# A state-space layer kernel: another order of the same operations on TensorE, ScalarE and VectorE

### What is the reference?

```python
x = x + block(rmsnorm(x, norm_w))
# block:
xb, z = split(x @ in_w.T)                   # 512 channels each
xb = silu(conv4(xb) + cb)                   # causal depthwise convolution, 4 taps
delta, Bm, Cm = split(xb @ xp_w.T)          # 16 + 16 + 16 columns
delta = softplus(delta @ dtw.T + dtb)       # the step size of each channel
dA = exp(delta * -exp(a_log))               # per token, channel and state
mi = delta * Bm * xb
v = 0.6 * v + mi                            # over the tokens
h = dA * h + v
y = (sum over states of h * Cm) + dp * xb
out = (y * silu(z)) @ ow.T
```

### What does the change do?

The operations stay the same; where they stand in the lists of each engine changes. In the ring of PSUM jobs the transpose of chunk c+2 (`xt`) now comes ahead of the two step projections (`dt`) of chunk c+1. On TensorE `x_proj` and `x_transpose` move to slot 2, `dt_proj` to slot 3, the output projection to slots 3 and 4, the x projections from slots 6 and 7 to slots 5 and 6, and `n_sum` of tiles 2, 3 and 0 between the halves of slots 4, 8 and 12. On ScalarE `seed(2)` comes before `dbc_copy`, `xnT_scale` before `softplus_in`, the first four exponentials of tile 1 before `z_silu`, and the copies of `xb` before the second half of tile 2's exponentials. On VectorE `softplus_sum` moves from slot 6 to 5 and `residual` from 4 to 6.

```diff
--- before.py
+++ after.py
@@ -99,7 +99,7 @@
     return divmod(u, NB)
 
 
-JOBS_IN = {"z": 0, "xp": 2, "dt": 3, "xt": 5, "x": 6, "conv": 8, "u": 10}
+JOBS_IN = {"z": 0, "xp": 2, "xt": 3, "dt": 4, "x": 6, "conv": 8, "u": 10}
 FRONT_0 = {"xt": 0, "x": 1, "conv": 3, "xp": 5, "dt": 6, "u": 8}
 FRONT_1 = {"xt": 12, "x": 13, "conv": 15}
 FRONT = 17
@@ -112,7 +112,7 @@
     if k == 1 and kind in FRONT_1:
         return FRONT_1[kind] + i
     m = k - {"z": 0, "xp": 1, "dt": 1, "u": 1, "xt": 2, "x": 2, "conv": 2}[kind]
-    gone = 5 if m == GC - 2 and kind == "u" or m == GC - 1 else 0
+    gone = 5 if m == GC - 2 and kind == "u" or m == GC - 1 else 1 if m == GC - 2 and kind == "dt" else 0
     return FRONT + JOBS * m + JOBS_IN[kind] + i - gone
 
 
@@ -608,41 +608,43 @@
                 square(2, 2)
                 x_norm(2, 2)
 
-            items = [("own", z_silu(0)),
+            items = [("own", exps(1, 0, 4)),
+                     ("own", z_silu(0)),
                      ("own", z_silu(1)),
                      ("front", xc_silu),
                      ("own", exp_ln),
-                     ("own", exps(1, 0, 10)),
+                     ("own", exps(1, 4, 10)),
+                     ("back", seed(2)),
                      ("front", dbc_copy),
                      ("own", exps(1, 10, N)),
-                     ("back", seed(2)),
+                     ("pre", xnT_scale),
                      ("own", set_next_diag),
                      ("front", softplus_in),
-                     ("pre", xnT_scale),
                      ("own", exps(2, 0, 8)),
                      ("front", softplus_ln),
                      ("back", seed(3)),
-                     ("own", exps(2, 8, N)),
                      ("pre", halo_front),
                      ("pre", xb_copy(0)),
+                     ("own", exps(2, 8, N)),
                      ("pre", xb_copy(1)),
                      ("pre", halo_keep),
                      ("own", keep_xc),
-                     ("own", exps(3, 0, 4)),
+                     ("own", exps(3, 0, 8)),
                      ("pre", conv_out(0)),
                      ("own", seed(0)),
-                     ("own", exps(3, 4, N)),
+                     ("own", exps(3, 8, N)),
                      ("pre", conv_out(1)),
                      ("front", ut_copy(0)),
+                     ("front", exps(0, 0, 4)),
                      ("front", ut_copy(1)),
-                     ("front", exps(0, 0, 4)),
+                     ("front", exps(0, 4, 8)),
                      ("front", ut_copy(2)),
                      ("own", seed(1)),
-                     ("front", exps(0, 4, 8)),
+                     ("front", exps(0, 8, 12)),
                      ("front", ut_copy(3)),
-                     ("front", exps(0, 8, 12)),
+                     ("front", exps(0, 12, 14)),
                      ("front", mid_copy),
-                     ("front", exps(0, 12, N)),
+                     ("front", exps(0, 14, N)),
                      ("far", square),
                      ("far", x_norm)]
 
@@ -880,36 +882,36 @@
 
             amid = [(0, "own", z_part(0, 0)),
                     (1, "own", z_part(1, 0)),
-                    (2, "late", out_proj(0, 0)),
-                    (3, "front", x_proj(0)),
-                    (6, "pre", x_part(0, 0)),
-                    (7, "pre", x_part(1, 0)),
-                    (8, "pre", conv(1, 0)),
+                    (2, "front", x_proj(0)),
+                    (3, "late", out_proj(0, 0)),
+                    (4, "back", n_sum(2)),
+                    (5, "pre", x_part(0, 0)),
+                    (6, "pre", x_part(1, 0)),
+                    (7, "pre", conv(0, 0)),
+                    (8, "back", n_sum(3)),
                     (9, "pre", conv(2, 0)),
-                    (10, "pre", conv(3, 0))]
+                    (10, "pre", conv(3, 0)),
+                    (12, "own", n_sum(0))]
 
             items = [(0, "own", z_part(0, 1)),
                      (0, "back", n_sum(1)),
                      (1, "own", z_part(1, 1)),
-                     (2, "late", out_proj(0, 1)),
-                     (2, "late", out_proj(1, 0)),
-                     (2, "late", out_proj(1, 1)),
-                     (3, "front", x_proj(1)),
-                     (4, "back", n_sum(2)),
-                     (4, "front", dt_proj),
-                     (5, "pre", x_transpose),
-                     (6, "pre", x_part(0, 1)),
-                     (7, "pre", x_part(1, 1)),
-                     (7, "pre", conv(0, 0)),
+                     (2, "front", x_proj(1)),
+                     (2, "pre", x_transpose),
+                     (3, "late", out_proj(0, 1)),
+                     (3, "front", dt_proj),
+                     (4, "late", out_proj(1, 0)),
+                     (4, "late", out_proj(1, 1)),
+                     (5, "pre", x_part(0, 1)),
+                     (6, "pre", x_part(1, 1)),
                      (7, "pre", conv(0, 1)),
+                     (8, "pre", conv(1, 0)),
                      (8, "pre", conv(1, 1)),
-                     (8, "back", n_sum(3)),
                      (9, "pre", conv(2, 1)),
                      (9, "front", b_transpose),
                      (10, "pre", conv(3, 1)),
                      (11, "front", u_block(0)),
                      (12, "front", u_block(1)),
-                     (12, "own", n_sum(0)),
                      (13, "front", u_block(2)),
                      (14, "front", u_block(3)),
                      (15, "front", mid_state)]
@@ -1072,9 +1074,9 @@
 
             items = [(1, "back", gate(1)),
                      (3, "own", zero_carry),
-                     (4, "late", residual),
                      (5, "back", gate(2)),
-                     (6, "front", softplus_sum),
+                     (5, "front", softplus_sum),
+                     (6, "late", residual),
                      (7, "front", correction),
                      (8, "front", step_size),
                      (9, "back", gate(3)),
```

### Where does the old version spend its time?

One profiled execution on the slowest core, in us unless ns is written; L12 is line 12 of the kernel. 1 busy time (PEld: TensorE's weight loads), 2 busy tenths in 40 slices (PEclk: granted clock), 3 DMA queues, 4 the chain that ended last, 5 costly groups with the idle time before them and its releaser, 6 DMA issues. The chain is left out here.

```text
span 2782.9 us, 35571 instructions
## 1 busy us (share of the span) xinstructions
PE 2403.8 (86%) x10344; PEld 1326.9 (48%) x10344; DVE 1899.4 (68%) x3026; ACT 1772.1 (64%) x3962; POOL 1979.1 (71%) x1039
## 2 busy tenths in 40 slices
PE   6989989899999999989989899999999884529994
PEld 3444444444444444444444444444444433516662
DVE  1777777777777777767767777777777894563222
ACT  5777767777777777767767777777777761302213
POOL 0688877887877887777777788887877893016773
PEclk8999999999999999989989999999999976559997
DMA  4588778888888888878878878888878898404546
GB/s 133 92 147 143 136 138 145 150 147 145 146 145 145 146 148 160 153 138 155 148 142 144 148 137 148 146 147 146 148 143 146 149 163 187 167 15 88 99 102 151
DMA packets 294127, 388.04 MB, mean 139 GB/s; under 512 B 16800, under 2 KB 206496, under 8 KB 293984
## 3 DMA queue, kind: packets, MB, share of 16 engines
q0 software_dynamic: 215120, 255.89, 60.5%
q1 hardware_dynamic: 77344, 130.65, 13.7%
q10 hardware_dynamic: 1584, 0.54, 0.1%
HBM read 122.26 MB, written 34.08 MB: 56 GB/s over the span
## 5 line engine op out<-in xcount | busy, mean ns | idle before, releaser
L1123 POOL TENSOR_TENSOR da<-da,cb 128x1024 f32<-128x1024 f32 x512 | 1425.6, 2784 | 417.6 <-DVE first L1027 255.7
L1022 DVE TENSOR_TENSOR_SCAN da<-da,pv 128x512 f32<-128x512 f32 x1024 | 1194.0, 1208 | 17.7
L577 ACT ACTIVATE da<-dl,rate 128x256 f32<-128x256 f32 x2048 | 851.0, 497 | 173.2 <-PE pY L841 167.0
L813 PE MATMUL pv<-mv,ut 64*128 64x256 f32 x4096 | 792.3, 467 | 29.2 <-DVE da L1022 13.1
L813 PEld LDWEIGHTS pv<-mv,ut 64*128 64x128 f32 x4096 | 338.8, 202 | 479.3 <-issue 271.2
L1016 DVE TENSOR_TENSOR pv<-pv,first 128x16 f32<-128x16 f32 x512 | 91.6, 179 | 374.0 <-PE pv L813 365.3
L687 PE MATMUL pp<-xnT,w_in 128*128 128x256 f32 x1024 | 327.3, 448 | 21.4 <-ACT xnT L453 21.4
L718 PE MATMUL pp<-xb,wdiag 128*128 128x256 f32 x1024 | 284.0, 407 | 37.2 <-ACT xb L461 36.9
L841 PE MATMUL pY<-da,ident 128*128 128x256 f32 x512 | 163.4, 448 | 125.1 <-ACT pY L414 75.1
L687 PEld LDWEIGHTS pp<-xnT,w_in 128*128 128x128 f32 x1024 | 197.1, 214 | 143.2 <-issue 80.7
L718 PEld LDWEIGHTS pp<-xb,wdiag 128*128 128x128 f32 x1024 | 181.2, 193 | 127.0 <-issue 62.4
(11 more groups left out here) (163 smaller groups left out, 2683.5 us busy)
## 6 DMA issues: line engine op xcount, KB each, us to landing
da<-da POOLq DMA_DIRECT2D x128, 1024.0 KB, 8.8
cb<-c_rows SPq DMA_DIRECT2D x128, 512.0 KB, 5.9
da<-da POOLq DMA_DIRECT2D x128, 512.0 KB, 5.5
da<-da POOLq DMA_DIRECT2D x128, 256.0 KB, 8.2
xo<-seq SPq DMA_DIRECT2D x32, 256.0 KB, 6.8
seq<-xo SPq DMA_DIRECT2D x32, 256.0 KB, 2.2
w<-in_w SPq DMA_DIRECT2D x16, 512.0 KB, 5.8
x_in<-seq SPq DMA_DIRECT2D x31, 256.0 KB, 5.9
```

The costliest lines, as they stand in the source:

```text
L577: ins_ = act.activation(da[et][:, :, n, :], dl[q][:, et, :].rearrange("p (b t) -> p b t", b=NB), ACT.Exp, scale=rate[c // NC][:, et, n:n + 1])
L813: return pe.matmul(pv[u % 2][:, to, k * HT:(k + 1) * HT], ut[q][b][rows, et * P:(et + 1) * P], mv[q][b][rows, to, 0:HT], start=True, stop= ...
L1022: dve.tensor_tensor_scan(a[:, to], a[:, to], v[:, to], 0.0, ALU.mult, ALU.add).then_inc(s["scan_done"], 1)
L1123: pool.tensor_tensor(h, h, cb[:, b, :], ALU.mult).then_inc(s["p_done"], 1)
```

### How long did it take before?

| | us |
|---|---|
| median of 3 runs | 2770.91 |
| lowest, highest | 2770.01, 2774.65 |
| the profiled execution | 2785.01, span 2782.9 |

### What was predicted before the run?

TensorE, 91% busy at mean clock 0.90, was taken to set the pace; 3.2 + 7 - 2.5, nearly 8 us a chunk, was cut to 3.3 us, 105 us over 32 chunks, giving 2665 us, range 2590 to 2765 us.

### Faster or slower?

Run time went down by 1.2%.

| | before | after |
|---|---|---|
| median, us | 2770.46 (4 runs) | 2738.45 (4 runs) |
| lowest, highest, us | 2769.47, 2774.65 | 2734.15, 2744.53 |
| ratio | 1 | 0.9883, 95% interval 0.9857 to 0.9909 |
| the profiled execution, span, us | 2782.9 | 2742.6 |

The change made the kernel 1.2% faster: 32 us of the 105 us that were forecast. The time lies inside the range that was given, but the gain is less than a third of the one expected.

What follows compares the result with a forecast made beforehand.

Steps and rivals of the forecast that it cites:

- What the old wait cost: TensorE's sum of tile 2 waits 2.71 us a chunk for ScalarE's seed; half speed behind it costs another 7 us.
- The upper sum of nearly 8 us a chunk: Gain per chunk at full clock: 3.2 us of waits removed plus 7 us of clock minus 2.5 us of new waits.
- the new, shorter waits: On TensorE: x projection in slot 2 for the silu, 1 us; step projection in slot 3 for xnT_scale, 1 to 2 us.
- 3.2 - 2.5: TensorE's waits per chunk: 3.2 us removed (2.71 for the seed, 0.49 for xnT), 2.5 us added by the moves.
- If these shorter waits leave the clock at full: Condition for the nearly 8 us a chunk: TensorE's clock does not fall behind the added waits in slots 2 and 3.
- near 2735 us: Case where TensorE's clock falls all the same behind the new waits: only some 1 us a chunk is left.
- strongest counter-case, 2815 us: Step projection's wait for xnT_scale lowers the clock; unit 4's input states come 1.4 us later each chunk; slower, chance 0.13.
- the discount of more than 4 us a chunk: Nearly 8 us cut to 3.3 us a chunk: GpSimd 80% and VectorE 77% busy, sums' DMA waits up to 4.1 us growing.

### Why the prediction of 2665 us was wrong

**The main cause.** The kernel gained 32 us (2770.5 to 2738.5 us) where 105 us were forecast, because the change removed one wait of TensorE and brought two new costs. Removed is the 2.7 us wait of the sum of tile 2 for ScalarE's seed, behind which TensorE's clock stayed at its lower level for up to 13.6 us; with the seed moved alone on the old kernel it took 2688.5 us instead of 2772.4 us, 84 us less. The new costs are VectorE's softplus_sum, which grew from 1.22 to 3.24 us, and the step projection's wait of 1.7 us for xnT_scale, with the clock down again behind it. With both of them taken out of the changed kernel it took 2559.4 us, 179 us less.

**What the old wait cost: right in kind, too high for the seed alone.** The prediction read a fifth of the time at half speed out of the mean clock of 0.90 and put all of it on the wait for the seed: 2.7 us of wait and 7 us of clock, 9.7 us a chunk. Moving the seed alone gave 2.6 us a chunk (84 us over 32). The mean clock between 200 and 2000 us rose only from 0.91 to 0.96, and TensorE now waited 43.0 us for VectorE's scans, with the lower clock behind 23 of 26 such waits. VectorE in turn waited for the decays of the next tile (118.5 us, against 104.8 us in the old kernel). In the changed kernel, where ScalarE starts tile 1's exponentials earlier, these waits are 16.5 us; that this move shortens them was not tried alone. The other moves are at any rate not only a loss. With its two new costs removed, the changed kernel is 129 us faster than the one with the seed moved alone (2559.4 against 2688.5 us).

**The upper sum of nearly 8 us a chunk: met by another kernel, and in part by luck.** It was worked out for the case that the new, shorter waits leave the clock at full. With the two costs removed a chunk takes 62.9 us against 70.5 us, 7.6 us less, and the clock is 1.00. The parts differ from the forecast: between 200 and 2000 us TensorE's busy time fell by 5.3 us a chunk (64.8 to 59.5) where the clock was to bring 7, and its idle time by 2.3 us (5.7 to 3.4) where the waits were to bring 3.2 - 2.5 = 0.7. The changed kernel does not meet the condition.

**"If these shorter waits leave the clock at full": the step that failed first.** The new waits had been sized fairly: 1 to 2 us estimated and 1.7 us measured for xnT_scale, 1 us estimated and 1.4 us measured for the x projection in slot 2. Behind the second the clock stayed up (25 waits). Behind the first it fell in 22 of 26 cases: in one chunk looked at closely four matmuls take 2.07 us instead of 1.13 us, the window of 4 us there has a clock of 0.57, and VectorE waits 5.0 us for its next input states. With xnT_scale moved ahead of six exponentials (2.49 us on ScalarE), and nothing else, the changed kernel took 2648.5 us, 90 us or about 2.8 us for each of 32 chunks. The prediction had named this outcome, near 2735 us, and held it less likely. That its number came is partly luck, since it held neither the cost of softplus_sum nor what the other moves brought. Its strongest counter-case, 2815 us, rested on the same lower clock and on late input states for the unit of VectorE behind it. Both came, but the kernel got faster: the waits for the seed (67.2 us in 1800 us) and most of those for the decays (104.8 to 16.5 us) were gone.

**softplus_sum: a term missing from the sum.** The diff moves it one slot earlier, and puts the gate between it and the small product that also releases GpSimd's multiplication. The prediction priced that as nothing. In the old order the addition started 0.17 us before GpSimd and took 1.22 us, and GpSimd took 3.26 us; in the new order GpSimd starts 0.16 us before the addition, which takes 3.27 us. With the two swapped back inside slot 5 the kernel took 2664.6 us, 74 us less. The trace of the old kernel, with the addition at 1.22 us and the multiplication beside it at 3.26 us where others take 2.35 us, already showed that the two collide and that the second pays. The Trainium skill, page "SBUF — State Buffer", section "SBUF: two separate sides", says that a VectorE operation with two SBUF inputs and a GpSimd operation that reads SBUF contend for one port pair, and that whoever starts first holds it for its whole instruction. The trace agrees in both orders. The gate, which reads PSUM and one SBUF tile and so is not of that form, takes 0.42 us beside a running multiplication.

**The DMA waits: right in kind, and not what limits.** The prediction took more than half of the upper sum away, because GpSimd and VectorE were busy and the sums would wait longer for their DMAs in a shorter chunk. In the changed kernel they do: 53.1 us instead of 19.2 us between 200 and 2000 us, mostly the sum of tile 0, which was moved between the halves of slot 12. With that sum alone put back behind the slot the kernel took 2672.3 us, 66 us less. But on top of the other two edits the same edit gave nothing (2562.7 against 2559.4 us). In the kernel whose chunk takes 62.9 us the DMA waits come to 45.4 us in 1800 us, in pieces of 0.7 us on average, the clock stays at 1.00, and GpSimd, busy 1572.68 of 1800 us (87%), still follows. So the discount of more than 4 us a chunk stood on resources that had room.

**What stays open.** The DMA wait of tile 0 loses most of its clock cost already when softplus_sum alone is put right: the lower clock then stands behind 1 of 31 such waits instead of 20 of 27. The waits are then also shorter, 1.24 us on average instead of 1.97 us, but that this is the reason is only argued. The wait for xnT_scale has the same length in the kernel with the sum of tile 0 put back, and there the clock fell behind only 13 of 27; what decides that was not found. The two costs removed without the seed's move were not tried, nor was any other of the moves alone.

### What carries over to other kernels?

When an order change removes a wait, list for each engine what now stands in front of every moved instruction and what it has to wait for: here removing a new wait of 1.7 us was worth 90 us, as much as removing the old one of 2.7 us had brought (84 us), because TensorE's clock fell behind both. Two instructions of VectorE and GpSimd that one event releases together can have an order too, as the addition and the multiplication had here, and it decided which of them took 2 us or 1 us longer; put the one on the critical path first, with nothing between. And try the smallest part of a change alone: here one moved line was worth 84 us and the whole set of moves 32 us.

### What did the runs show of the hardware that was not expected?

- TensorE's clock fell to its lower level behind a wait of only 1.67 us (0.57 in the window from 1680 to 1684 us, 1.00 in the next). Behind the old wait of 2.71 us it was still at 0.50 in the window from 1652 to 1656 us, 8 us later. In the kernel with both costs removed, waits of 0.7 us (45.4 us in 66) and 1.3 us (36.4 us in 28) left the mean clock at 1.00 over 1800 us.
- The length of the wait alone does not tell. Behind the same wait of 1.71 us for xnT_scale the clock fell in 22 of 26 cases in the changed kernel, and in 13 of 27 with the sum of tile 0 put back behind slot 12.
- A blocked instruction of VectorE shows as busy: 3.24 us of busy time for an addition that takes 1.22 us, with 0.0 us of idle time before it. VectorE's busy time went up between the kernels, 1360 to 1424 us in 1800 us, though it did only 2.5% more work there (2058 and 2109 instructions).
- Edits worth 74 and 90 us singly gave 179 us together, and a third, worth 66 us singly, added nothing (176 us for all three). What a single edit is worth can be gone once others are made.
